# One ring of seven accumulator banks, and paired maxima, in a fused attention and feed-forward kernel

**Profiler page.** The page is one execution under the profiler, slowest core; times in us unless marked ns, Lnnn a source line. Parts: engine busy times, 40 slices in busy tenths (PEclk is TensorE's granted clock), DMA queues, the critical chain, the costliest instruction groups (busy, mean ns, idle before and its releaser), DMA issues.

```text
span 1140.9 us, 18845 instructions
## 1 busy us (share of the span) xinstructions
PE 944.9 (83%) x6928; PEld 634.7 (56%) x6928; DVE 681.7 (60%) x1719; ACT 530.2 (46%) x909; POOL 311.0 (27%) x526
## 2 busy tenths in 40 slices
PE   3759888888787979899898989798889898868886
PEld 2635434434345656566666566565555555558876
DVE  6327466566475667667666766576657574235653
ACT  2202455555353645464454545364546454533433
POOL 0052031121212232323223232232323323223433
PEclk9856889889698999999899999898989898988998
DMA  4523512312222222131312222211111111111110
GB/s 126 186 101 116 159 61 93 126 57 99 78 91 81 90 77 102 50 118 58 118 41 75 82 95 82 78 38 67 48 67 49 61 53 49 37 48 39 39 39 19
DMA packets 75597, 88.20 MB, mean 77 GB/s; under 512 B 9073, under 2 KB 57842, under 8 KB 75506
## 3 DMA queue, kind: packets, MB, share of 16 engines
q1 hardware_dynamic: 75506, 87.00, 22.3%
HBM read 48.45 MB, written 38.01 MB: 76 GB/s over the span
## 4 chain that ended last, share of the span: by engine, by line
PE 48%; DMA 16%; ACT 11%; SPq 9%; DVE 9%; issue 5%; POOL 1%; POOLq 0%; ACTq 0%; DVEq 0%
PE XMp L478 16%; PE Sp L581 9%; ACT Pt L746 8%; PE Vp L598 8%; DMA o_scratch<-On 7%; PE XMp L546 6%; PE XMp L560 5%; SPq L340 5%; DVE m L887 2%; DMA r_scratch<-dr 2%; PE XMp L570 2%; SPq L348 2%; DMA oT_hi<-r_scratch 2%; ACT work L737 1%; DVE work L877 1%
## 5 line engine op out<-in xcount | busy, mean ns | idle before, releaser
L887 DVE TENSOR_REDUCE m<-XMp 128x1 f32<-128x512 f32 (+3 forms) x768 | 388.4, 552 | 287.1 <-PE XMp L570 190.3
L746 ACT ACTIVATE Pt<-Sp 128x1024 f32<-128x1024 f32 (+3 forms) x384 | 309.9, 807 | 178.9 <-PE Sp L581 177.7
L581 PE MATMUL Sp<-Qs,Ks 50*128 50x512 f32 (+3 forms) x768 | 178.9, 462 | 72.4 <-ACT Pt L746 68.8
L581 PEld LDWEIGHTS Sp<-Qs,Ks 50*128 50x128 f32 x768 | 75.6, 193 | 233.5 <-ACT Pt L746 166.5
L560 PE MATMUL XMp<-Ks,Qs 48*128 48x512 f32 (+3 forms) x768 | 171.1, 381 | 30.7 <-DVE m L887 16.5
L598 PE MATMUL Vp<-Pt,Vg 128*32 128x512 f32 (+3 forms) x1536 | 178.9, 527 | 1.2 <-POOL Pt L1006 1.2
L478 PE MATMUL XMp<-nT_hi,w_hi 128*128 128x256 f32 x512 | 118.5, 315 | 40.0 <-DVE work L877 33.8
L1003 POOL TENSOR_TENSOR spare_p<-spare_p 1x1 f32<-1x1 f32 x128 | 24.3, 190 | 419.7 <-ACT Pt L746 419.7
L1013 POOL TENSOR_TENSOR hh_lo<-work,hh_hi 128x256 fp32r<-128x256 f32 x128 | 94.7, 740 | 120.1 <-ACT hh_hi L686 120.0
L560 PEld LDWEIGHTS XMp<-Ks,Qs 48*128 48x128 f32 x768 | 94.4, 204 | 49.1 <-DVE m L887 31.0
L478 PEld LDWEIGHTS XMp<-nT_hi,w_hi 128*128 128x128 f32 x512 | 85.4, 208 | 45.8 <-DVE work L877 36.5
(11 more groups left out here) (100 smaller groups left out, 1264.9 us busy)
## 6 DMA issues: line engine op xcount, KB each, us to landing
Qs<-qk_scratch SPq DMA_DIRECT2D x136, 96.0 KB
Ks<-qk_scratch SPq DMA_DIRECT2D x136, 96.0 KB
qk_scratch<-qk_hi SPq DMA_DIRECT2D x16, 512.0 KB, 2.8
qk_scratch<-qk_lo SPq DMA_DIRECT2D x32, 256.0 KB, 3.2
qk_scratch<-qk_hi SPq DMA_DIRECT2D x32, 256.0 KB, 3.2
o_scratch<-On SPq DMA_DIRECT2D x32, 256.0 KB, 4.9
work<-in_x SPq DMA_DIRECT2D x21, 256.0 KB, 3.0
work<-o_scratch SPq DMA_DIRECT2D x32, 128.0 KB
```

Of the source, the lines that this page charges most:

```text
L581: mm = nc.tensor.matmul(Sp[:, half, 0:n], Ks[par][lo:lo + 50, p, kb * P:(kb + 1) * P], Qs[par][lo:lo + 50, p, q0:q0 + n], start=True, stop ...
L746: nc.scalar.activation(Pt[:, s % 2, 2 * p:2 * p + 2, 0:n], Sp[:, :, 0:n], ACT.Exp, scale=SCALE).then_inc(exp_done, 1)
L887: nc.vector.tensor_reduce(dst, Mp[:, n % MB, 0:w], AX.X, ALU.max, negate=True).then_inc(m_red, 1)
```

**Timings so far.**

- time, median of three runs (lowest to highest): 1152.42 us (1145.0 to 1163.54)
- the profiled execution: time, span: 1142.66 us, 1140.9 us
- PE busy: 944.9 us (83%)
- DVE busy: 681.7 us (60%)
- ACT busy: 530.2 us (46%)
- POOL busy: 311.0 us (27%)
- maxima, VectorE, L887: 768 instructions, 388.4 us busy
- exponentials, ScalarE, L746: 384 instructions, 309.9 us busy

**Computes.**

```python
# x: (4, 1024, 256), 16 heads of 16, FFN width 1024, all float32
def _L0_attn_ref(x, Wq, Wk, Wv, Wo, bo):
    q, k, v = ...                          # (x @ W.T), split into heads
    scores = jnp.einsum('bhqd,bhkd->bhqk', q, k) / math.sqrt(Dh)
    scores = jnp.where(causal, scores, -jnp.inf)
    attn = jax.nn.softmax(scores, axis=-1)
    out = jnp.einsum('bhqk,bhkd->bhqd', attn, v)
    return out.transpose(0, 2, 1, 3).reshape(B, S, D) @ Wo.T + bo

def _L0_ffn_ref(x, W1, W2, W3):
    hidden = jax.nn.silu(x @ W1.T) * (x @ W3.T)
    hidden = fwht(hidden)                  # Walsh-Hadamard transform, normalised
    return hidden @ W2.T

x = x + _layernorm(_L0_attn_ref(_layernorm(x), Wq, Wk, Wv, Wo, bo))
x = x + _layernorm(_L0_ffn_ref(_layernorm(x), W1, W2, W3))
```

**Change tried.** Sp, Mp and Xp, seven banks, become one tensor Rp. A program lays out all uses in TensorE's order and gives each the least recently used bank, or, for the scores and the maxima, the least recently used pair of neighbouring banks; before a use TensorE waits for the readers of what stood in its banks. Each maxima pair is reduced by one VectorE instruction, after both heads' products. The feed-forward's second product ("down") is split into two uses with a bank each, one copy each, where one bank had served both halves. The tanh of the feed-forward now always waits until the buffer it writes has been read.

```diff
-MB = 3
+RING = 7
@@
-     (8, 0): ("down", 0), (10, 0): ("ln2T", 0), (11, 0): ("v", 0)},
-    {("down", 0): (9, 1), ("v", 0): (11, 1)},
+     (8, 0): ("down", 0), (9, 1): ("down", 1), (10, 0): ("ln2T", 0), (11, 0): ("v", 0)},
+    {("v", 0): (11, 1)},
@@
+def ring_of_banks():
+    order = [((kind, j, a), 1) for a in range(4) for kind, j in FRONT_USES] + [(("had", n, 0), 2) for n in range(2)]
+
+    def body(t, par, second, maxima, front, wo_stage, ffn_stage):
+        uses = uses_of(second, maxima, front, wo_stage, ffn_stage)
+        for s in range(NS):
+            for place in range(2):
+                if second:
+                    order.append((("score", 2 * s + place, t), 2))
+                if maxima:
+                    order.append((("max", 2 * s + place, t + 1), 2))
+                for spot in (0,) if place == 0 else (1, 2):
+                    order.extend(((kind, j, tile_of(kind, j, t)), 1) for (kind, j), at in uses.items() if at == (s, spot))
+
+    each_body(body)
+    banks, former, last = {}, {}, {b: (-1, None) for b in range(RING)}
+    for n, (use, count) in enumerate(order):
+
+        chosen = min((range(b, b + count) for b in range(RING + 1 - count)),
+                     key=lambda group: (max(last[b][0] for b in group), sum(last[b][0] for b in group)))
+        banks[use] = list(chosen)
+        former[use] = [u for i, u in enumerate(last[b][1] for b in chosen) if u and u not in [last[b][1] for b in chosen[:i]]]
+        last.update({b: (n, use) for b in chosen})
+    return banks, former
@@
+            def wait_for_banks(*use):
+                for before in FORMER[use]:
+                    s, n = read(*before)
+                    pe.wait_ge(s, after(s, n))
@@ max_piece
+                wait_for_banks("max", k, t)
                 for half in range(2):
-                    lo, n = 64 * half, 2 * k + half
-                    if not (isinstance(t, int) and t == 0 and n < MB):
-                        pe.wait_ge(m_red, after(m_red, 2 * NM * t + n - MB + 1))
-                    mm = nc.tensor.matmul(Mp[:, n % MB, 0:w], Qs[par][lo:lo + 48, p, i * P:(i + 1) * P],
+                    lo = 64 * half
+                    mm = nc.tensor.matmul(pair("max", k, t)[:, half, 0:w], Qs[par][lo:lo + 48, p, i * P:(i + 1) * P],
                                           Ks[par][lo:lo + 48, p, k0:k0 + w], start=True, stop=not diag)
@@ scores
-                pe.wait_ge(exp_done, after(exp_done, 2 * NS * t + 2 * s + p))
+                wait_for_banks("score", 2 * s + p, t)
@@ ScalarE's reader
-                    if j >= 2 and not maxima:
+                    if j >= 2:
                         act.wait_ge(f_w, 8 * f + j - 1)
@@ reduce_piece
-                for half in range(2):
-                    n = 2 * k + half
-                    dve.wait_ge(m_full, 2 * NM * t + n + 1)
-                    h = 2 * p + half
-                    dst = m0[:, h, i:i + 1] if r == 0 else m1[:, h, i - 4:i - 3]
-                    nc.vector.tensor_reduce(dst, Mp[:, n % MB, 0:w], AX.X, ALU.max, negate=True).then_inc(m_red, 1)
+                dve.wait_ge(m_full, 2 * NM * t + 2 * k + 2)
+                dst = m0[:, 2 * p:2 * p + 2, i] if r == 0 else m1[:, 2 * p:2 * p + 2, i - 4]
+                nc.vector.tensor_reduce(dst, pair("max", k, t)[:, :, 0:w], AX.X, ALU.max, negate=True).then_inc(m_red, 1)
```

More of the change, by code:

```diff
@@ L84 @@
      (3, 1): ("ffn", 4), (4, 1): ("ffn", 5), (5, 0): ("attn", 0), (5, 2): ("maxT", 0), (6, 0): ("ffn", 6),
-     (7, 0): ("ffn", 7), (8, 0): ("down", 0), (10, 0): ("ln2T", 0)},
-    {("down", 0): (9, 1)}, FULL.places, FULL.lo_before, FULL.lo_after)
+     (7, 0): ("ffn", 7), (8, 0): ("down", 0), (9, 1): ("down", 1), (10, 0): ("ln2T", 0)},
+    {}, FULL.places, FULL.lo_before, FULL.lo_after)
 EARLY = Plan(
@@ L93 @@
     {(0, 0): ("ffn", 0), (0, 1): ("ffn", 1), (1, 0): ("ffn", 2), (1, 1): ("ffn", 3), (2, 0): ("ffn", 4),
-     (2, 1): ("attn", 0), (3, 0): ("ffn", 5), (3, 1): ("ffn", 6), (4, 0): ("ffn", 7), (8, 0): ("down", 0),
+     (2, 1): ("attn", 0), (3, 0): ("ffn", 5), (3, 1): ("ffn", 6), (4, 0): ("ffn", 7), (8, 0): ("down", 0), (8, 1): ("down", 1),
      (10, 0): ("ln2T", 0)},
@@ L113, in uses_of, with tile_of @@
     uses = plan_of(second, maxima, front, wo_stage or ffn_stage).uses
[L114 to L120, removed]
+    return {u: at for at, u in uses.items() if has.get(u, has.get(u[0]))}
+def tile_of(kind, j, t):
+    return {"lnT": t + 5, "qk": t + 5, "v": t + 5, "maxT": t + 1 - j, "attn": t - 4, "ln2T": t - 4, "ffn": t - 5, "down": t - 5}[kind]
 def diagonal(s):
@@ L156, in each_body @@
     body(20, 0, False, False, False, False, True)
+def ring_of_banks():
[19 more added lines that the diff above has]
+    return banks, former
+BANKS, FORMER = ring_of_banks()
 def block(nc, x, wqT, wkT, wvT, woT, bo, w1T, w3T, w2T, had, ident, upper, out):
@@ L237, in w13_part, with bank, bank2, pair @@
             return w13[half][:].rearrange("p m k n -> p (m k n)")[:, bass.ds(1024 * t, 1024)]
-        Sp = ctx.enter_context(nc.psum_tensor("Sp", [P, 2, 512], F32))
         Vp = ctx.enter_context(nc.psum_tensor("Vp", [P, 512], F32))
[L242 to L246, removed]
+        Rp = ctx.enter_context(nc.psum_tensor("Rp", [P, RING, 512], F32))
+        def bank(*use):
+            return Rp[:, BANKS[use][0], :]
+        def bank2(*use):
+            return bank(*use).rearrange("p (j d) -> p j d", j=2)
+        def pair(*use):
+            b, c = BANKS[use]
+            return Rp[:, b:c + 1, :]
         consts_in = sem("consts_in")
@@ L481, in split_products, with read, x_part @@
                 return mm
[L483 to L493, removed]
+            def read(kind, j, n):
+                return {"lnT": (a_lo, n + 1), "qk": (a_qklo, 2 * n + j + 1), "v": (a_vout, n + 1), "had": (had_out, j + 1),
+                        "maxT": (m_row, 2 * n + j + 1), "attn": (c_raw, n + 1), "ln2T": (c_lo, n + 1),
+                        "ffn": (f_h, 8 * n + j + 1), "down": (f_raw, 2 * n + j + 1),
+                        "score": (exp_done, 2 * NS * n + j + 1), "max": (m_red, NM * n + j + 1)}[kind]
+            def wait_for_banks(*use):
+                for before in FORMER[use]:
+                    s, n = read(*before)
+                    pe.wait_ge(s, after(s, n))
+            def x_part(kind, j, i, n):
+                if i == 0:
+                    wait_for_banks(kind, j, n)
+                half = bank(kind, j, n)[:, i * QT:(i + 1) * QT]
+                a = c = f = n
                 if kind == "lnT":
@@ L515, in x_part @@
                         return
-                    pe.wait_ge(m_cat, 2 * (t - j) + j + 1)
-                    nc.tensor.matmul(Xp[0:32, bank, 0:P], mcat[:, j].rearrange("p h n i -> p (h n i)").bitcast(F32),
+                    pe.wait_ge(m_cat, 2 * n + j + 1)
+                    nc.tensor.matmul(half[0:32, 0:P], mcat[:, j].rearrange("p h n i -> p (h n i)").bitcast(F32),
                                      identF[:], start=True, stop=True).then_inc(m_T, 1)
@@ L541, in x_part @@
                 elif kind == "down":
+                    if i == 1:
+                        return
                     for k in range(NF):
-                        if i == 0:
+                        if j == 0:
                             pe.wait_ge(f_lo, after(f_lo, 8 * f + k + 1))
[L545 to L548, removed]
+                        for m, (lh, rh) in enumerate(((0, 0), (0, 1), (1, 0))):
+                            mm = nc.tensor.matmul(half, hh[lh][:, k, j * P:(j + 1) * P], w2[rh][:, k, :],
+                                                  start=(k == 0 and m == 0), stop=(k == NF - 1 and m == 2))
+                    mm.then_inc(f_down, 1)
+                    return
                 if i == 1:
@@ L563, in max_piece, with mask_piece @@
                         mm.then_inc(m_full, 1)
-            def mask_piece(k):
+            def mask_piece(t, k):
                 _, _, _, _, w, diag = piece(k)
@@ L569, in mask_piece @@
                     for half in range(2):
-                        nc.tensor.matmul(Mp[:, (2 * k + half) % MB, w - P:w], identB[:], maskB[:],
+                        nc.tensor.matmul(pair("max", k, t)[:, half, w - P:w], identB[:], maskB[:],
                                          start=False, stop=True).then_inc(m_full, 1)
@@ L577, in scores @@
                     pe.wait_ge(mrow_in[c], after(mrow_in[c], 64 * (t + 1)))
-                pe.wait_ge(exp_done, after(exp_done, 2 * NS * t + 2 * s + p))
+                wait_for_banks("score", 2 * s + p, t)
                 for half in range(2):
                     lo = 64 * half
-                    mm = nc.tensor.matmul(Sp[:, half, 0:n], Ks[par][lo:lo + 50, p, kb * P:(kb + 1) * P],
+                    mm = nc.tensor.matmul(pair("score", 2 * s + p, t)[:, half, 0:n], Ks[par][lo:lo + 50, p, kb * P:(kb + 1) * P],
                                           Qs[par][lo:lo + 50, p, q0:q0 + n], start=True, stop=True)
@@ L600, in pv @@
```

(90 more changed lines are left out.)

**Effect.** Run time went up by 1.9%.

The changed kernel took 1172.16 us (median of four runs, 1169.87 to 1175.71), the kernel before 1154.12 us beside it (median of four, 1145.0 to 1163.54). The ratio is 1.0186, 95% interval 1.0116 to 1.0255; it compares the means of the fast runs, without one slow run of the kernel before, 1163.54 us. The kernel became slower by nearly 2%, where 1122 us was forecast.

What follows compares the result with a forecast made beforehand. The prediction took TensorE to bound the full bodies. Its terms, 35 us from exponential waits plus 10 from VectorE waits less 15 for new waits and copies, gave 30 us off 1152: 1122 us, range 1090 to 1158.

Steps and rivals of the forecast that it cites:

- TensorE bounds the full bodies, so only its idle time can be given back: Full bodies, 500 to 610 us: TensorE busy 95.78 of 110 us, so the change can give back only some 13%.
- The ring takes away about half of the 68.8 us that scores wait for the former exponential: Score pairs' 122 waits for the former exponential: other banks let the next scores go ahead, taking away 35 us.
- New waits for late readers, and extra copies, cost 15 us: TensorE's new waits for late readers, and the extra copies of the split product: a cost of 15 us.
- One reduction of a pair saves VectorE 50 us, and TensorE 10 of it: 384 maxima pairs: about 150 ns each, some 50 us of VectorE; TensorE's waits for VectorE shrink by 10 us.
- The strongest way to the other side: a late reduction holds up scores, at 1160 us: Shared ring: late reductions hold up scores, exponentials and values; 0.1 us in each of 384 places beyond the gain gives 1160 us.
- The last stretch, 188 us without scores, stays as it is: End of the kernel: a stretch of 188 us, taken to have no scores, was claimed to stay unchanged.

**Why the prediction was wrong.**

The main cause: the ring gave scores and maxima banks that the feed-forward had used 3 to 5 uses earlier, and those are read last by VectorE, behind the reduction of the next place. TensorE works in order, so it stood 53.0 us before scores and maxima for that reader, in 50 waits, where before it had not stood there for it at all. With the plan changed only so that feed-forward banks are reused later (6 to 10 uses), the kernel took 1137.9 us instead of 1172.16; with only VectorE's reader moved ahead of the reduction it took 1141.07; the kernel before took 1155.28 beside these two.

- **"TensorE bounds the full bodies, so only its idle time can be given back."** The direction was not right: in bodies 5 to 11, which have the feed-forward, its idle time grew from 55.7 to 69.8 us. And most of the idle time that was to be given back did not lie there: of the 68.8 us that scores waited for the former exponential, 31.8 fell before the end of tile 4 and only 18.6 into bodies 5 to 11.
- **"The ring takes away about half of the 68.8 us that scores wait for the former exponential."** It took away more: 0.4 us are left before scores and 11.2 us before maxima, where the prediction had expected some to come back. Where no feed-forward shares the ring this is a gain: to the end of tile 4 the waits for exponentials fell from 31.8 to 9.7 us, and tile 4 ends at 327.9 us instead of 343.2. (The kernel before, and the same with VectorE's reader moved, which changes nothing so early, differ by 10 us there, 343.2 and 353.6, so that the size is loose; all four kernels that were run with the ring end the stretch between 327.9 and 333.0.)
- **"New waits for late readers, and extra copies, cost 15 us."** This is the step that failed. The prediction named the mechanism, some scores standing on banks that the feed-forward's reader holds, and gave it no price from the trace. The rows were there: in the trace before, as in the one after, a feed-forward bank is free only after its tanh (0.39), the next place's reductions (1.29; 1.23 in the kernel after) and two reads (0.42 each), while the exponential that it replaced takes 1.02. The wait for a quick reader was exchanged for one for a slow reader: 53.0 us, and 17.5 more for VectorE's low parts of other uses before scores and maxima (8.5 + 4.0 + 3.7 + 1.3): 70.5 us where 15 had been put down. The extra copies were not the matter: ScalarE's busy time grew by 2.3 us in all. The gains were larger than forecast too, 57.2 us instead of 35 from the exponentials (68.8 to 0.4 + 11.2) and 18.4 instead of 10 from the waits for VectorE that were there before (16.5 to 9.9 and 33.8 to 22.0); so the named waits came out nearly even, and with smaller ones TensorE's idle time grew by 11.2 us.
- **"One reduction of a pair saves VectorE 50 us, and TensorE 10 of it."** VectorE's reductions fell by 24.1 us only (388.4 to 364.3); two single ones of 512 columns in a row had taken 1.28 us together where the pair takes 1.23. For the time it meant nothing: with single reductions in the same ring the kernel took 1173.49 us.
- **"The strongest way to the other side: a late reduction holds up scores, at 1160 us."** The side was the right one, but the reader was another: TensorE's waits for the reductions fell from 16.5 to 9.9 us. And the size was too small: 0.1 us in each of 384 places are 38 us, the new waits came to 70.5.
- **"The last stretch, 188 us without scores, stays as it is."** It did: from the end of tile 14 to the end of the span the kernels took 186.7 and 184.6 us. But it was misread; it is without maxima (the last of their products starts at 952.8 us), and scores go on in it to 1006.3.
- **What the prediction had no term for: the clock.** In the profiled executions TensorE's busy time grew by 17.4 us (944.9 to 962.3) for the same 6928 matmuls, more than its idle time (11.2 us). The rows of bodies 5 to 11, the same work before and after, show why (stretch, length, TensorE's busy time and matmuls; the third number from the end is the granted clock):

```profile
343.17:779.47 436.30, 380.61 (x2986) 258.12 (x2986) 287.12 (x731) 220.38 (x387) 123.05 (x215) 0.96 0.23 78
```

```profile
327.92:796.90 468.98, 399.21 (x2986) 270.23 (x2988) 272.86 (x562) 224.74 (x394) 122.64 (x215) 0.92 0.21 72
```

Busy time times granted clock is nearly the same, 380.6 x 0.96 = 365 and 399.2 x 0.92 = 367, so that the 18.6 us of busy time that came there are the lower clock. (Over a whole span this product holds less well: it is 845 to 864 in the six profiled executions.)

Stretches of 4 us of the kernel after show how the clock moved; the columns are the same.

```profile
398.00:402.00 4.00, 2.33 (x19) 1.60 (x17) 3.70 (x12) 1.78 (x5) 2.16 (x4) 0.99 0.49 178
402.00:406.00 4.00, 4.00 (x25) 3.29 (x26) 1.95 (x3) 1.38 (x4) 1.46 (x3) 0.59 0.18 61
418.00:422.00 4.00, 1.68 (x8) 1.68 (x9) 2.64 (x7) 1.70 (x3) 0.74 (x1) 0.62 0.20 66
422.00:426.00 4.00, 4.00 (x21) 3.34 (x21) 1.45 (x3) 1.55 (x3) 0.00 (x0) 0.53 0.12 45
426.00:430.00 4.00, 4.00 (x38) 3.18 (x38) 2.15 (x4) 2.53 (x5) 0.74 (x1) 1.00 0.00 0
```

TensorE is busy for 2.33 of 4 us, and in the next 4 us the clock is granted at 0.59, mostly the lower level of 1.2 GHz: busy all the time, it gets 25 matmuls done. After 1.68 of 4 us, with the clock at 0.62, come 21 at 0.53, and 38 when the clock is back at 1.00. Of the 165 stretches of 2 us from 390 to 720 us, 10 had a granted clock under 0.75 in the kernel before, 25 after, and 17 and 18 in the kernel with feed-forward banks reused later and the one with VectorE's reader moved, in one execution of each. So in these bodies low stretches came with the waits, and some went with them. Over whole spans and all runs the clock does not tell the kernels apart so well: 0.891 to 0.919 before, 0.891 to 0.901 in the changed kernel, and 0.882 to 0.902 with the reader moved, which was 31 us faster than the changed kernel. A run that changes the clock alone was not made, and how the loss divides between standing still and running slowly is not shown by an experiment.

The Trainium skill, page "TensorE: Matmul & The Clock Gate", section "A second HAM failure mode: psum-queue depth-cycling", tells of a kernel that cycles through PSUM banks and idles TensorE so often for a moment that its clock swings between the two levels. This trace agrees, with 25 low stretches against 10; that the short stops are the cause of them no run here shows.

What stays open: with the waits for the feed-forward's reader gone or mostly gone, the ring still brings the full bodies no gain that the profiled executions show (437.0 us for bodies 5 to 11 with the reader moved, 443.5 with feed-forward banks reused later, 436.3 before). The second of these kernels again waits 42.4 us for exponentials, the first 24.2 us for reductions; no run was made to find out whether another order of banks has neither.

**What to carry to other kernels.**

When buffers of several uses are put into one ring, choose by when a buffer comes free, not by when it was last taken: count the reader's whole chain, with what stands before it in its engine's order. A shared ring on an engine that works in order lets the slowest reader stop everything; price this by the duration of each reader's chain beside that of the wait that goes. Where TensorE is the bound, short stops can go along with a lower granted clock and so with more busy time, as here (0.96 to 0.92 in bodies 5 to 11): look at both sums.

**What the runs showed of the hardware that was not expected.**

Reductions of 128x512 had a mean of 685 ns each, but two right after one another took 1.28 us together in the trace before, and the pair in one instruction takes 1.23 us:

```profile
504.76 1.28 DVE L887 TENSOR_REDUCE m<-XMp 128x1 f32<-128x512 f32 x2
```

Part of the fixed time that the single rows show was already overlapped by the next instruction. Pairing is worth some 60 ns a pair here (24.1 us in 384), not the 150 that the single rows promise (685 ns at 512 columns, 282 at 128), so that more than half of that time had cost nothing.
